# Causal attention in squares of 64 tokens, with key sums per 64 tokens, in a six-layer transformer kernel on eight cores

## The edit

Each chunk of 128 tokens is cut into two chunks of 64. The off-diagonal score squares are no longer made: a score step is 32 products of 128 columns instead of 16 of 256 and 16 of 128, in one step for both head halves, with two mask instructions of 1,024 elements for each row in place of four. The product with the values becomes 64 products of 64 columns over 64 rows each (it was 32 of 128 columns over 128 rows), in two turns with other work between them. The state product becomes 32 products of 64 columns (it was 16 of 128), with four starting sums per task. The sums come from the values held twice, whole and with one half of the rows zero, so that a key-value product has 64 columns instead of 32. GpSimd writes the second copy with one multiplication by a 0/1 mask of 256 elements a row per task. On VectorE one instruction takes the sums out of PSUM, and two add them to the state, in place of four that read PSUM. Every engine's order of steps and the table of banks are new too, in the loop and at the end.

```diff
-STEADY = [("AVM", 1, (4, 5)), ("HT", 2, (6,)), ("KT", 0, (7,)), ("SC0", 0, (0, 1, 2, 3)), ("XD", 3, (6,)),
-          ("W1b", 2, (5,)), ("T", 1, (4,)), ("W1a", 2, (7,)), ("VP", -1, (6,)), ("SC1", 0, (0, 1, 2, 3)), ("AT", 1, (4,)),
-          ("QP", -1, (5,)), ("KP", -1, (7,)), ("W2", 2, (6,)), ("WO", 1, (4,)), ("LQK", -1, (0, 1, 2, 3)), ("KV", 0, (7,))]
+STEADY = [("AVM", 1, (4, 5)), ("HT", 2, (6,)), ("KT", 0, (7,)), ("SC", 0, (0, 1, 2, 3)), ("XD", 3, (6,)),
+          ("W1b", 2, (5,)), ("T", 1, (4,)), ("W1a", 2, (7,)), ("VP", -1, (6,)), ("AT", 1, (4,)), ("QP", -1, (5,)),
+          ("KP", -1, (7,)), ("WO", 1, (4,)), ("W2", 2, (6,)), ("LQK", -1, (0, 1, 2, 3)), ("KV", 0, (7,))]
...
-                    for g in range(4):
-                        if g % 2 == 0:
-                            claim(pe, step, t, slice(g, g + 2))
-                        product(g, first, 0, slice(0, 2), 1, first)
-                        product(g, second, 1, slice(0, 2), 0, second)
-                    for g in range(4):
-                        product(g, first, 1, slice(0, 1), 0, first)
-                        ins = product(g, second, 0, slice(1, 2), 2, second)
...
+                    for f in range(2):
                         for s in range(CPT):
+                            for g in range(4):
+                                rg = slice(32 * g, 32 * g + 32)
+                                for h in range(2):
+                                    at, to = CH * s + HALF * h, CH * (2 * f + s)
+                                    ins = nc.tensor.matmul(P[HALF * h:HALF * h + HALF, g, to:to + CH],
+                                                           PK[rg, buf, f, at:at + HALF],
+                                                           QE[rg, buf, 4 * f + 2 * s + h].rearrange("p a i -> p (a i)"),
+                                                           start=True, stop=True, skip_group_check=True)
...
+                def attend_squares(t, turn):
...
+                    for s in range(CPT):
+                        for par in range(2):
+                            for g in range(4):
+                                for h in range(2):
+                                    f, rows_ = (h + turn) % 2, slice(HALF * h, HALF * h + HALF)
+                                    to, at = 32 * ((g + f) % 4), CH * s + HALF * h
+                                    ins = nc.tensor.matmul(attn_bank(f)[to:to + 32, at:at + HALF],
+                                                           VP[rows_, WHOLE, buf, s, 8 * f + 2 * g + par, :],
+                                                           SM[rows_, buf, g, f, s, par, :],
+                                                           start=(turn == 0 and s == 0 and par == 0), stop=False,
+                                                           skip_group_check=True)
+                    ins.then_inc(chunks_done if turn else turned, 1)
...
-                    for s in range(CPT):
-                        if s == 0 and opens:
+                    for s, h, before in ((0, 0, (1 - buf, 1, 1)), (0, 1, (buf, 0, 0)), (1, 1, (buf, 0, 1)), (1, 0, (buf, 1, 0))):
...
+                                ins = nc.tensor.matmul(attn_bank(f)[to:to + 32, at:at + HALF],
+                                                       SF[rg, before[0], before[1], before[2], f, :],
+                                                       PQ[rg, buf, f, at:at + HALF], start=False, stop=True,
...
                     if full_task(it - 1):
+                        attend_squares(it - 1, 1)
                         attend_state(it - 1)
...
-                def mask(t, f, pair):
+                def mask(t, pair):
...
+                def early_values(t):
...
+                    emptied(pool, "VP", t)
...
+                    nc.gpsimd.tensor_tensor(early, every, EARLYM[:, :, :].rearrange("p s a -> p (s a)").unsqueeze(2).unsqueeze(3)
+                                            .to_broadcast([128, CPT * HT_, 2, DH]), ALU.mult).then_inc(early_ready, 1)
```

More of the change, by code:

```diff
@@ L226, in sandwich @@
         KTK = sb("phi_k_tok", [128, 2, CPT, 2, 128])
-        VP = sb("v_padded", [128, 2, CPT, HEADS, 32])
-        SM = sb("scores_masked", [128, 2, 4, CPT, 2, 2, HALF])
-        SF = sb("state", [128, 2, CPT, 2, 32])
+        VP = sb("v_padded", [128, 2, 2, CPT, HEADS, 32])
+        SM = sb("scores_masked", [128, 2, 4, 2, CPT, 2, HALF])
+        SF = sb("state", [128, 2, CPT, 2, 2, 32])
         OS = sb("attn_num_den", [128, 2, CPT, CH])
@@ L275, in sandwich @@
         GF = QS[:, 0]
+        LBT, WR, WM = (WA[:, l, 0:2 * D].rearrange("p (n d) -> p n d", n=2) for l in range(3))
         P = ctx.enter_context(nc.psum_tensor("banks", [128, 8, 512], F32))
@@ L399, in released @@
         def released(eng, bank, held):
-            if held is not None and held[0] in ("SC0", "SC1"):
-                eng.wait_ge(scores_masked, 4 * nth(held[1]) - (3 if held[0] == "SC0" else 1) + bank // 2)
+            if held is not None and held[0] == "SC":
+                eng.wait_ge(scores_masked, 2 * nth(held[1]) - 1 + bank // 2)
             elif held is not None and held[0] == "AVM":
@@ L425, in column, with v_pair, key_sums @@
             return COL[:, COLUMNS[name] + n:COLUMNS[name] + n + 1]
-        def v_pair(buf, s, t, g):
-            heads = VP[:, buf, s, HT_ * t:HT_ * t + HT_, :].rearrange("p (a b) (q c) -> p a (b q) c", b=2, c=SLOT)
-            return heads[:, g, 0::3, :]
+        def v_pair(buf, s, f, g):
+            heads = VP[:, :, buf, s, HT_ * f:HT_ * f + HT_, :].rearrange("p k (a b) (q c) -> p k a (b q) c", b=2, c=SLOT)
+            return heads[:, :, g, 0::3, :]
+        def key_sums(t):
+            return half("KV", t).rearrange("p (s k f c) -> p s k f c", s=CPT, f=2, k=2)
         with nc.Block() as block:
@@ L506, in attend_chunks, with warm_behind_tables @@
-                def attend_chunks(t, halves=range(2)):
-                    buf = t % 2
[L510 to L515, removed]
-                        for s in range(CPT):
[L517 to L524, removed]
+                def warm_behind_tables(n):
+                    pe.wait_ge(col_ready, 1)
+                    keep_warm(n, WARM_LATER)
@@ new lines, in scores @@
+                def scores(t):
+                    buf = t % 2
+                    claim(pe, "SC", t)
+                    logits_read(pe, t, False)
+                    logits_read(pe, t, True)
+                    for f in range(2):
+                        for s in range(CPT):
+                            for g in range(4):
[6 more added lines that the diff above has]
+                                                           start=True, stop=True, skip_group_check=True)
+                                if f == 1 and s == CPT - 1 and g % 2 == 1:
+                                    ins.then_inc(scores_full, 1)
@@ new lines, in attend_squares @@
+                def attend_squares(t, turn):
+                    buf = t % 2
+                    if turn == 0:
+                        if t == 0:
+                            pe.wait_ge(col_ready, 1)
+                        emptied(pe, "VP", t)
+                        claim(pe, "AVM", t)
+                        pe.wait_ge(scores_masked, 2 * nth(t))
+                    else:
+                        pe.wait_ge(turned, nth(t))
+                    for s in range(CPT):
[10 more added lines that the diff above has]
+                    ins.then_inc(chunks_done if turn else turned, 1)
@@ L699, in layers @@
                 def layers(it):
+                    if it == 0:
+                        x_by_feature(it - 3)
                     if full_task(it - 1):
-                        attend_chunks(it - 1)
+                        attend_squares(it - 1, 0)
+                    if it == 0:
+                        keep_warm(3, WARM_LATER)
+                    if it == -1:
+                        feature_tables()
                     if full_task(it - 2):
@@ L812, in add_row @@
                     first = what[1] == 0 or what == SUM
+                    if first:
+                        bank_free(p, what[0])
                     nc.tensor.matmul(by_chunk(q_half(what, p)), IDN[:, :], row.unsqueeze(1).to_broadcast([128, CPT, D]),
@@ L921, in end @@
                     key_values(P0)
+                    project_low(O0, "QP", 0)
+                    second_product(L3, "W1b", (2, 3))
+                    second_product(L3, "W1a", (0, 1))
                     logits(O0)
-                    second_product(L3, "W1b", (2, 3))
                     keys_by_token(P1)
-                    second_product(L3, "W1a", (0, 1))
-                    scores(O0, 0)
+                    values(P1)
+                    x_by_feature(L3)
+                    scores(O0)
@@ L927, in end @@
                     keys_by_token(O0)
-                    x_by_feature(L3)
-                    values(P1)
-                    scores(O0, 1)
+                    project(O1, "QP", 0)
```

(106 more changed lines are left out.)

457 lines of the change are left out of this document (209 added, 248 removed).

## The computation

```python
Qc = Qp.reshape(b, h, c, CHUNK, m)            # CHUNK = 128, m = 8
kv = jnp.einsum('bhclm,bhcld->bhcmd', Kc, Vc)
kv_pre = jnp.cumsum(kv, axis=2) - kv
scores = jnp.einsum('bhcim,bhcjm->bhcij', Qc, Kc)
scores = jnp.where(jnp.tril(...), scores, 0.0)
num = einsum('bhcij,bhcjd->bhcid', scores, Vc) + einsum('bhcim,bhcmd->bhcid', Qc, kv_pre)
den = scores.sum(-1) + einsum('bhcim,bhcm->bhci', Qc, ks_pre)
out = num / (den[..., None] + ATT_EPS)
```

## Baseline

| | |
|---|---|
| device time, median of three runs | 338.87 us |
| the three runs | 338.68, 338.87, 340.51 us |
| span of the profiled execution, slowest core (all cores) | 337.4 us (333.4 to 337.4) |
| TensorE matmul busy | 319.4 us (95%), 6409 records |
| TensorE weight load busy | 269.1 us (80%) |
| VectorE / ScalarE / GpSimd busy | 244.4 / 215.7 / 155.0 us |
| VectorE mask of the scores, 88 times | 103.8 us |
| GpSimd subtraction of 256 elements a row, mean of 22 | 0.738 us |
| chain that ended last, TensorE's share | 84% |
| TensorE busy from 95 to 150 us | 54.91 of 55 us |
| TensorE busy from 260 to 290 us | 27.32 of 30 us |
| TensorE busy from 290 us to the end | 39.04 of 47.4 us |

### Profiler output for the unedited kernel

One profiled execution on the slowest core, in us unless ns is written; L12 is line 12 of the kernel. 1 busy time (PEld: TensorE's weight loads), 2 busy tenths in 40 slices (PEclk: granted clock), 3 DMA queues, 4 the chain that ended last, 5 costly groups with the idle time before them and its releaser, 6 DMA issues.

```text
span 337.4 us, 15259 instructions; the slowest of 8 cores (333.4 to 337.4 us)
## 1 busy us (share of the span) xinstructions
PE 319.4 (95%) x6409; PEld 269.1 (80%) x6409; DVE 244.4 (72%) x565; ACT 215.7 (64%) x463; POOL 155.0 (46%) x233
## 2 busy tenths in 40 slices
PE   8978999999999999999999999999999997899993
PEld 7866888788888888888888888888878775668873
DVE  4577678678778778878678878778759557666865
ACT  2535867767876876876776876776864693535340
POOL 3511547525636624735533744543737253035432
PEclk9999999999999999999999999999999999999998
DMA  7202200110200020100120100021700000000000
GB/s 121 103 2 96 67 3 4 33 53 16 67 4 2 33 66 5 65 4 2 35 65 4 65 4 16 22 65 17 208 6 4 0 3 2 4 2 2 1 3 31
DMA packets 4631, 11.00 MB, mean 33 GB/s; under 512 B 652, under 2 KB 2004, under 8 KB 4564
## 3 DMA queue, kind: packets, MB, share of 16 engines
q1 hardware_dynamic: 4032, 9.66, 9.4%
q10 hardware_dynamic: 532, 0.37, 0.9%
HBM read 9.76 MB, written 0.26 MB: 30 GB/s over the span
## 4 chain that ended last, share of the span: by engine, by line
PE 84%; DVE 5%; issue 5%; ACT 4%; POOL 2%; POOLq 0%; DVEq 0%; ACTq 0%
PE banks L520 11%; PE banks L669 11%; PE banks L491 11%; PE banks L591 7%; PE banks L606 7%; PE banks L599 6%; PE banks L649 6%; PE banks L540 4%; PE banks L624 3%; PE banks L568 3%; PE banks L615 3%; PE banks L656 3%; PE banks L556 2%; PE banks L475 2%; PE banks L573 2%
## 5 line engine op out<-in xcount | busy, mean ns | idle before, releaser
L1382 DVE TENSOR_TENSOR scores_masked<-banks,causal 128x1024 f32<-128x1024 f32 x88 | 103.8, 1219 | 24.2 <-PE banks L491 22.4
L1782 POOL TENSOR_TENSOR ln_rstd<-ln_var_eps,minus_half 128x2 f32<-128x2 f32 x22 | 15.5, 705 | 74.7 <-DVE ln_var_eps L1402 74.3
L520 PE MATMUL banks<-scores_masked,v_padded 128*32 128x128 f32 x1408 | 45.3, 274 | 1.6 <-issue 1.2
L669 PE MATMUL banks<-w_ffn,ff_feat 128*128 128x128 f32 x352 | 43.8, 276 | 0.4 <-ACT ff_feat L1138 0.4
L491 PE MATMUL banks<-phi_q_by_parity,phi_k 32*64 32x256 f32 (+1 forms) x1408 | 42.3, 334 | 1.4 <-DVE scores_masked L1382 0.5
L1056 ACT ACTIVATE lines_squares<-banks,b_qk 128x256 f32<-128x256 f32 x92 | 36.1, 474 | 10.4 <-PE banks L573 10.4
L669 PEld LDWEIGHTS banks<-w_ffn,ff_feat 128*128 128x128 f32 x352 | 41.3, 192 | 1.2 <-issue 0.6
L520 PEld LDWEIGHTS banks<-scores_masked,v_padded 128*32 128x32 f32 x1408 | 38.2, 110 | 3.1 <-issue 3.1
L1138 ACT ACTIVATE ff_feat<-banks,tables_by_feature 128x256 f32<-128x256 f32 x88 | 36.7, 479 | 5.5 <-PE banks L656 4.0
L491 PEld LDWEIGHTS banks<-phi_q_by_parity,phi_k 32*64 32x64 f32 x1408 | 27.7, 131 | 12.6 <-issue 4.4
L1073 ACT ACTIVATE phi_q<-banks 128x512 f32<-128x512 f32 x22 | 13.2, 598 | 35.9 <-PE banks L591 35.9
(11 more groups left out here) (155 smaller groups left out, 734.2 us busy)
## 6 DMA issues: line engine op xcount, KB each, us to landing
w_ffn<-packed_w_ffn SPq DMA_DIRECT2D x6, 512.0 KB, 4.0
layer_rows<-packed_layer_rows SPq DMA_DIRECT2D x5, 512.0 KB, 3.7
w_attn<-packed_w_attn SPq DMA_DIRECT2D x5, 256.0 KB, 2.6
x_in_tok<-x SPq DMA_DIRECT2D x4, 128.0 KB, 5.9
q_int<-packed_q_int SPq DMA_DIRECT2D x1, 384.0 KB, 5.4
lora_a<-packed_lora_a SPq DMA_DIRECT2D x1, 384.0 KB, 7.6
q_bias_rows<-packed_q_bias SPq DMA_DIRECT2D x1, 384.0 KB, 9.2
layer_rows<-packed_layer_rows SPq DMA_DIRECT2D x1, 320.0 KB, 8.0
```

The costliest lines, as they stand in the source:

```text
L520: ins = nc.tensor.matmul(attn_bank(f)[to:to + 32, CH * s:CH * s + CH], VP[:, buf, s, 8 * f + 2 * g + par, :], SM[:, f, g, 1 - s, :, par, : ...
L669: ins = nc.tensor.matmul(chunks("W2", t)[:, s, :], Y[:, t % 2, f, CH * s:CH * s + CH], WD[:, l, f, :], start=(first and s == 0 and f == ti ...
L1382: nc.vector.tensor_tensor(SM[:, f, 2 * pair:2 * pair + 2].rearrange("p g s h a i -> p g s (h a i)"), by_chunk_, MASK[:, :, :, :, :].rearra ...
```

## On the chip

Slower: a run takes 14.1% more time than it did.

The changed kernel took 386.8 us (median of four runs, 385.6 to 390.0), the kernel before 338.9 us. The ratio is 1.141, with a 95% interval of 1.135 to 1.147. The forecast was 331 us. In some executions the cores of one die take some per cent longer at a lower granted clock; such runs are left out of all times here, so some kernels have fewer than four.

What follows compares the result with a forecast made beforehand. TensorE was taken to bound the loop; 0.33 us less per task, times 22 tasks, takes about 7 us off 338.87, and the end 1 us more, giving 331 us, range 322 to 343.

Steps and rivals of the forecast that it cites:

- VectorE's saving: Two masks fewer per task on VectorE, about 2.4 us, buy nothing in the loop, only some waits in the last 78 us.
- Scores: Score step per task: 64 records of 128 columns at 18 ns, 1.15 us instead of 1.68, so 0.53 us less.
- Values, states and key-value products: Per task, at 14 ns for 64 columns: values 0.15 us less, states 0.3 us more, key-value records 0.05 us more.
- The step that failed: In the loop, TensorE is busy 54.91 of 55 us, so each task's time is the sum of what it issues.
- The strongest way to the other side: Records over 64 or 32 rows held to 18 ns: 0.9 us more against 0.53 less per task; kernel near 347 us.
- The product of scores and values in two turns: In the loop, the second turn waits for the first, but transposes lie between them; no size given.
- GpSimd's second copy of the values: GpSimd's 24 extra products, 0.74 us each, fit in its idle half.
- The end: After 260 us, with waits on masks, states and bank handovers: half as many masks and new order take 1 us off.

## Afterwards

### Why the prediction was wrong

The main cause first, of 386.8 us in place of 338.9: cut into more and shorter records, TensorE's products use up its instructions faster than they are fetched. TensorE then stands still with no other engine to wait for, 38.7 us in the changed kernel against 1.7 before, and behind the long stalls its clock falls.

- **VectorE's saving**, said to be worth nothing in the loop: right. VectorE's busy time fell by 41 us (244.4 to 203.4) and the kernel took 48 us longer.
- **Scores**: 64 records of 128 columns were put at 18 ns, 1.15 us for a task in place of 1.68. Measured 1.12 and 1.66 us. Right.
- **Values, states and key-value products**: short records were put at 14 ns. Inside a burst the value records took 12.3 ns, 1.58 us per task against the 1.8 forecast; the states 0.79 us where no stall fell, 0.9 forecast; the key-value products 0.59 us against 0.28, so 0.31 more where 0.05 was forecast, a term sized too small. The misses cancel: the sum of the steps without stalls is 0.35 us less per task, forecast 0.33. One reading was off besides: the 1.95 us taken for 64 value records before the change stand in a row of the timeline with 52 records; a whole step of 64 takes 1.89 us, and 30 ns for one stays right.
- **The step that failed** is "each task's time there is the sum of what TensorE issues", kept for the changed kernel. It puts at nothing the time in which TensorE has no instruction to issue. That term was 1.7 us before the change, and became 38.7 us. The change raises TensorE's instructions from 13,383 to 17,534, and it puts 224 short records of a task into some 4.6 us (key-value, value and state products, 123.3 to 128.0 us in the trace), among only six long ones.
- **How the stream runs dry**: it comes in blocks of 256 instructions, each entered 1.2 us or more after its transfer has ended, the next fetched every 3.3 to 4 us at best. At 12.3 ns for a record, two instructions, a block is gone in 1.6 us. After the change 35 gaps of 48.2 us stand at place 187 or 188 modulo 256 of the stream, before 6 of 4.2 us. With nothing changed in the kernel before but its value and state products cut into 64 columns (17,447 instructions), it took 392.0 us; with the value products alone cut (16,199), 382.0 us. With so many of the new products left out that the changed kernel had 12,726 instructions, it took 324.8 us, where the left-out work explains only some 30 of the 62 us.
- **The second part of the loss**: behind the long stalls the granted clock fell to 1.2 GHz, for 29.9 us against 4.0; up to 13 us of TensorE's work there are due to it, as an estimate. That is read from the profile; no run took the clock apart from the stalls, and two of the falls (311.6 and 338.9 us) stand at waits for ScalarE and VectorE, the second of them 2 us behind a stall.
- **The strongest way to the other side** was a floor of 18 ns for each short record, ending at 347 us. That floor isn't there for value and state records (12.3 ns measured), and the loss was six times as large (48 us against 8). The chance of 0.2 for a slower kernel thus rested on another mechanism than the one that came.
- **The product of scores and values in two turns**, the second said to be covered by transposes: right, no stall stands ahead of it beyond those at block borders. **GpSimd's second copy of the values**, said to fit into its idle half: nearly right; a wait of 2.4 us for it stands ahead of one key-value product, and without the copy the kernel took 381.5 us.
- **The end**: 1 us was to be gained from fewer masks. After 260 us the trace shows block borders and half-clock stretches there too (the clock fell at 270.7, 287.7, 311.6 and 338.9 us), so the gain can't be read off. It was not tested.

What stays open: how the weight transfers and the fetch get into each other's way. The three longest stalls coincide with such transfers, but no run moved one.

### What to carry to other kernels

Cutting matmuls into smaller tiles saves columns and costs instructions; count the instructions of each burst (two per record, two records per float32 product) and hold them against the rate at which the queue's instruction packets arrive, here 256 in 3.3 to 4 us, before adding up the prices of single records. Idle time marked "issue" in the middle of a step, at a constant place modulo 256 of the stream, was an empty instruction store here. Moving steps to thin out such a burst helps only where it opens no new wait for another engine: with the score step and the key-value product of the changed kernel moved between longer records, its "issue" time fell by 22 us, waits for ScalarE rose by as much, and it took 399.8 us in place of 386.8.

### What the runs showed of the hardware

- In the changed kernel products of 64 columns, with weights of 64 or 32 rows by 32 columns, start every 12.3 ns when the instructions are there (64 in 0.79 us); the key-value products of 64 columns, with weights of 128 by 32, start every 18 ns (32 in 0.59 us).
- The kernel before is already near the edge: 9 of its 51 blocks were entered within 1.7 us of their packet's end, and gaps of 0.5 to 0.9 us stand at six borders. Cutting its value products in two, 21% more instructions (13,383 to 16,199), cost 43 us.
- A fetch of one 16 KB block took about 1.1 us. Three began two microseconds or more late, each with 512 KB or more of weights under way.
